# GpSimd's state sums one step later, the gate of the sums moved from DVE to GpSimd, mask loads and additions later, output products half a step earlier

## The chip, the cores and the metric

The kernel runs on one core of one Trainium2 chip. The metric is the device time of one execution in microseconds (us); each number below is either the median of three runs or read from one profiled execution. The engines are called PE (matrix products), DVE (vector), ACT (scalar functions), POOL (GpSimd) and SP (the queue that issues the transfers).

## What is computed

Two blocks of a vision network on 32 images of 56 x 56 positions with 64 channels. Each block adds a mixer and then a mixture of experts to its input:

```
x = x + conv3x3(ln(x))                       # block 0, mixer
t = t + experts(ln(t), 8 experts of 128)     # block 0, tokens
x = x + mamba(ln(x))                         # block 1, mixer (adds its own input too)
t = t + experts(ln(t), 8 experts of 64)      # block 1, tokens
```

An expert's hidden layer is weighted by the router's top two of eight before its output product. The mamba part is a scan over the 56 rows of a column with 16 states for each of 128 inner channels:

```
h = dA_t * h + dBu_t            # for each state s
y = sum over s of h * C_t
y = (y + xc * D_skip) * silu(z)
out = W_out y, then an RMS norm
```

## The kernel before

One image is cut into 8 chunks (two halves of the width, each in groups of 4, 4, 3 and 3 column quadruples; a chunk has 448 or 336 columns in its free dimension). Chunk k takes 16 steps, one per state s, so an image takes 128 steps. A table made by `ticks()` puts every job of the pipeline at a step, in the first half of the step ("early", ahead of the scan) or the second ("late"); a job belongs to stage F, M or B, which work on the next, the present and the last image. Each engine walks through the table and issues its part of each job in that order, so the table sets the order on each queue, and semaphores set the time. The body of the loop over images does all three stages.

In step t = 16 k + s:

- PE broadcasts row s of B into a PSUM bank for step t + 2 (`broadcast`, L1344; three banks, so it waits until DVE has finished the product of step t - 1).
- DVE multiplies that bank by dt*x (L1141), forms the product of step t - 1 with C (`product`, L1131, into one of four buffers of `state`), and scans (L1146).
- POOL adds the product of step t - 1 to the sum `ysum` (`accumulate`, L688). State 0 has no addition of its own: the first addition, in the step of state 1, takes both products.

After the 16 states DVE adds `xc * D_skip` (L1156) and multiplies by the gate `zg` (L1159), the job `post_gate`, in step 2 of the next chunk. PE's `post_out` (L1363) reads the result, for chunk 7 in the same step and else eight or nine steps later. The inputs of the next chunks are made in the same steps: `pre_in` and `pre_silu` (ACT) in step 3, `pre_gate` (DVE, L1098) in step 6, `pre_proj` (PE L1332) in step 7, `pre_log` (ACT L872/L874 and POOL L656) in steps 8 to 11, `pre_dt` (POOL L656, L669, L673) in step 12.

Experts run beside this in windows of 8 steps with 4 or 5 units each (a unit is one expert, or two of the 64-wide ones, on one group of columns): at steps 32, 96, 104 and 112 those of block 1 (tag b), at 40 to 88 those of block 0 (tag f). A unit's jobs are `mask_in` (SP loads its weights for all partitions, L584, once the unit three before has been weighed), `expert_in` (PE L1280, then ACT's gelu L815), `expert_weigh` (POOL multiplies by the weights, L696, once for each half of the width), `expert_out` (PE L1297, waits for the weighing). After a group's last unit ACT copies the sum (`y_copy`, L826), PE turns it (`y_t`, L1307) and DVE adds it (L1092). The last such addition of an image releases `store` (SP L522), behind which SP loads the next image (`load_x`, L516), whose sum DVE forms at once (L960).

## Time and profile before

| what | value |
|---|---|
| median of three runs | 14047.23 us (14040.62 to 14103.23) |
| profiled execution | 14061.96 us, of which its span is 14060.2 us |
| busy share of the span | DVE 77%, POOL 69%, PE 59%, ACT 58%, weight loads 23% |
| granted TensorE clock, mean | 0.71 of full speed |
| DMA queue, share of 16 engines | 45.5% |

The busy shares are means over stages that differ: with and without experts, 448 and 336 columns. Rows are therefore read from one image in the steady loop, from 4091.08 us (its first sum of `xin`) to 4526.57 us (the next one): 435.5 us.

### The profile page before, as it was taken

Reading aid. Unit: us, or ns where it says so; the run is one execution under the profiler, and the core shown is the slowest. Engines: PE = TensorE matmul, PEld = TensorE weight load, DVE = VectorE, ACT = ScalarE, POOL = GpSimd, SP = SyncE. Lnnn points to the kernel's source line nnn. Section 1 sums busy time; section 2 is a strip of 40 time slices with the busy share of each in tenths; the row PEclk is TensorE's granted clock in tenths of the full one; section 3 lists DMA queues with packets and bytes.
Section 4 is the critical chain, followed back from the end, with each engine's and each line's share of the span. In section 5 each row is a group of like instructions: output and inputs, shape, how many; then the busy total and the mean of one; then the engine's idle time right before and its main releaser. Section 6 shows DMA issues by size and latency. Waiting matters only on the chain. (4 is left out here: it accounts for less than half of the span.)

```text
span 14060.2 us, 164603 instructions
## 1 busy us (share of the span) xinstructions
PE 8316.3 (59%) x29383; PEld 3253.3 (23%) x29383; DVE 10775.9 (77%) x16877; ACT 8130.9 (58%) x15252; POOL 9737.1 (69%) x8859
## 2 busy tenths in 40 slices
PE   4566656665555655556555566555665555655555
PEld 2222222222222222222222222222222222222222
DVE  3877777777787777777778777777777787777876
ACT  3565556655556655566555665556655556655564
POOL 4676667676677766677666776667676677766675
PEclk7677667776777767777767767767777677776675
DMA  3454445544445444454444554444544445444453
GB/s 75 109 124 111 107 103 121 121 112 108 109 110 128 113 110 106 110 125 115 111 109 104 127 123 110 108 107 116 124 113 111 107 108 127 114 111 106 109 127 96
DMA packets 993603, 1575.67 MB, mean 112 GB/s; under 512 B 320400, under 2 KB 723008, under 8 KB 992320
## 3 DMA queue, kind: packets, MB, share of 16 engines
q1 hardware_dynamic: 992320, 1562.62, 45.5%
q14 instruction: 973, 7.97, 0.2%
q8 instruction: 310, 5.08, 0.2%
HBM read 1498.01 MB, written 64.23 MB: 111 GB/s over the span
## 5 line engine op out<-in xcount | busy, mean ns | idle before, releaser
L688 POOL TENSOR_TENSOR ysum<-ysum,state 128x448 f32<-128x448 f32 (+1 forms) x3584 | 3648.4, 1018 | 2880.5 <-DVE state L1131 2861.7
L1146 DVE TENSOR_TENSOR_SCAN pB<-dA,pB 128x448 f32<-128x448 f32 (+1 forms) x4096 | 3959.4, 967 | 3.8
L696 POOL TENSOR_TENSOR hid<-hid,mask 128x448 f32<-128x448 f32 (+1 forms) x3072 | 3161.2, 1039 | 86.5 <-ACT hid L815 47.8
L1141 DVE TENSOR_TENSOR pB<-dtx,pB 128x448 f32<-128x448 f32 (+1 forms) x4096 | 2276.3, 556 | 1091.7 <-PE pB L1344 953.0
L1344 PE MATMUL pB<-bc,pickm 128*128 128x448 bf16 (+1 forms) x4096 | 1668.9, 420 | 2271.0 <-DVE state L1131 2230.8
L889 ACT ACTIVATE dA<-dt,A 128x440 f32<-128x440 f32 (+1 forms) x4096 | 2151.9, 603 | 1079.2 <-POOL dt L669 1053.1
L1131 DVE TENSOR_TENSOR state<-pB,rows_b 128x448 f32<-128x448 f32 (+1 forms) x4096 | 2287.0, 558 | 150.7 <-DMA rows_b<-rows_d 133.5
L1297 PE MATMUL pY<-hid,wout_f 128*64 128x448 f32 (+1 forms) x4096 | 1162.3, 655 | 909.0 <-POOL hid L696 905.5
L815 ACT ACTIVATE hid<-pH,hbias_f 128x336 f32<-128x336 f32 (+1 forms) x2048 | 1086.5, 581 | 1025.3 <-PE pH L1280 1019.1
L1344 PEld LDWEIGHTS pB<-bc,pickm 128*128 128x128 bf16 x4096 | 424.7, 107 | 4564.9 <-DVE state L1131 3239.5
L1280 PE MATMUL pH<-dual_f,win_f 64*128 64x448 f32 (+1 forms) x4096 | 1179.0, 659 | 419.3 <-ACT hid L815 411.8
L656 POOL TENSOR_TENSOR lo<-lo,fac 128x448 f32<-128x448 f32 (+1 forms) x768 | 790.3, 1029 | 655.5 <-ACT fac L874 655.3
L815 ACT ACTIVATE hid<-pH,hbias_b 128x336 f32<-128x336 f32 (+1 forms) x1024 | 545.2, 583 | 718.8 <-PE pH L1280 717.7
L718 ACT ACT_TABLE_LOAD x719 | 922.5, 1283 | 13.2
L1092 DVE TENSOR_TENSOR x<-pM,x 112x512 f32<-112x512 f32 (+1 forms) x256 | 159.7, 624 | 828.1 <-PE pM L1307 828.1
L1280 PE MATMUL pH<-dual_b,win_b 64*128 64x336 f32 (+1 forms) x2048 | 669.5, 741 | 207.5 <-ACT hid L815 207.5
L1238 PE MATMUL pY<-cst,cw 128*64 128x336 f32 (+1 forms) x3072 | 673.1, 563 | 169.9 <-ACT square L789 90.5
L1297 PE MATMUL pY<-hid,wout_b 128*64 128x336 f32 (+1 forms) x2048 | 610.1, 685 | 160.2 <-POOL hid L696 158.0
L688 POOL TENSOR_TENSOR ysum<-state 128x448 f32<-128x448 f32 (+1 forms) x256 | 262.0, 1023 | 505.5 <-DVE state L1131 501.6
L1280 PEld LDWEIGHTS pH<-dual_f,win_f 64*128 64x128 f32 x4096 | 373.2, 223 | 950.2 <-ACT hid L815 738.5
L901 ACT ACTIVATE rsq<-pM 112x256 f32<-112x256 f32 (+1 forms) x256 | 90.6, 354 | 865.4 <-PE pM L1363 864.2
L1297 PEld LDWEIGHTS pY<-hid,wout_f 128*64 128x64 f32 x4096 | 239.9, 160 | 1444.3 <-POOL hid L696 1214.2
(177 smaller groups left out, 14353.0 us busy)
## 6 DMA issues: line engine op xcount, KB each, us to landing
rows_b<-rows_d SPq DMA_DIRECT2D x1024, 448.0 KB, 5.0
rows_b<-rows_d SPq DMA_DIRECT2D x1024, 336.0 KB, 4.7
mask<-weights_f_d SPq DMA_DIRECT2D x1024, 224.0 KB, 4.7
mask<-weights_f_d SPq DMA_DIRECT2D x1024, 168.0 KB, 4.4
mask<-weights_b_d SPq DMA_DIRECT2D x512, 224.0 KB, 4.4
mask<-weights_b_d SPq DMA_DIRECT2D x512, 168.0 KB, 3.5
xin<-in_x_dram SPq DMA_DIRECT2D x128, 196.0 KB
residual_d<-x SPq DMA_DIRECT2D x32, 784.0 KB, 4.9
```

The source lines that it names most:

```text
L656: TT(lo[:, :n], lo[:, :n], by[:, :n], ALU.mult).then_inc(sems["dt_product"], 1)
L688: TT(ysum[:, k % 2, :n], before, state[:, t % NST, :n], ALU.add).then_inc(sems["acc_done"], 1)
L696: TT(hid[:, slot, :n], hid[:, slot, :n], mask[:, m, wh, :n], ALU.mult).then_inc(sems["weighed"], 1)
L718: act.preload_act_table_set(tables)
L815: go(hid[:, WH * slot + wh, :n], pH[wh][:, :n], ACT.Gelu, bias=hbias[t][:, e:e + 1]).then_inc(sems["gelu_done"], 1)
L889: go(seqs(dA[:, s, :], n)[:, :, 1:H], seqs(dt[:, :], n)[:, :, 1:H], ACT.Exp, scale=A[:, s:s + 1]).then_inc(sems["decay_done"], 1)
L1131: dve.tensor_tensor(state[:, t % NST, :n], pB[t % BBANKS][:, :n], rows_b[:, t // GS % CSLOTS, r:r + n], ALU.mult).then_inc(sems["g_done"], 1)
L1141: dve.tensor_tensor(h, dtx[:, k % 2, :n], h, ALU.mult).then_inc(sems["dBu_done"], 1)
L1146: dve.tensor_tensor_scan(out=h, data0=dA[:, s, :n], data1=h, initial=0.0, op0=ALU.mult, op1=ALU.add).then_inc(sems["scan_done"], 1)
L1280: i = mm(pH[wh][:, :m], win[t][rs, e * 128:(e + 1) * 128], dual[t][rs, c0:c0 + m], start=True, stop=True)
L1297: i = mm(pY[wh * C:wh * C + C, :m], wout[t][:, e, :], hid[:, slot + wh, :m], start=False, stop=False, skip_group_check=True)
L1344: mm(bank[:, :m], pickm[:, s:s + 1].broadcast_to([128, 128]), bc[:, k % 2, :m], start=True, stop=True).then_inc(sems["B_ready"], 1)
```

## The change

- `accumulate` of step t now stands in step t + 2 on POOL, not t + 1, and state 0 has an addition like the others: `ysum` starts from `xc * D_skip`, which ACT writes in a new job `skip` in step 12 of the chunk before. DVE's `product` waits for the same sum as before, four steps older than its own.
- `post_gate` has one multiplication, on POOL, at the same place of the table (step 2).
- `mask_in` stands a step later in 35 of 48 units.
- `expert_out` stands half a step earlier in all 48 units: two halves of a step behind the unit's last weighing instead of three. `y_copy` moves with it.
- `y_t` of the four groups of tag b stands two steps later (one of them six); those of tag f keep their step.

```diff
+        put(p + 12, st, "skip", k)
...
-            half = max(2 * tick - 2 + ahead, free[-MSLOTS] if len(free) >= MSLOTS else 0)
+            half = max(2 * tick - 2 + ahead, free[-MSLOTS] + 2 if len(free) >= MSLOTS else 0)
...
             free.append(half + 2)
-            half += 2
+            half += 1
             put_half(half + 2, st, "expert_out", *pair)
             if pair[-1] == last[tag]:
                 put_half(half + 3, st, "y_copy", *pair[:2])
-                tick_ = half // 2 + (4 if tag == "f" and pair[1] < NG - 1 else 2)
+                tick_ = (half + 1) // 2 + (2 if (tag, pair[1]) == ("f", NG - 1) else 4)
...
 POOL, accumulate
-                if s == 0:
-                    return
                 n = cols(k)[-1]
                 pool.wait_ge(*nth("g_done", a, t + 1))
-                if s == 1:
-                    pool.wait_ge(*nth("out_copied", a, k - 1))
-                    before = state[:, (t - 1) % NST, :n]
+                if s == 0:
+                    pool.wait_ge(*nth("skip_done", a, k + 1))
                 else:
-                    pool.wait_ge(*nth("acc_done", a, k * (S - 1) + s - 1))
-                    before = ysum[:, k % 2, :n]
-                TT(ysum[:, k % 2, :n], before, state[:, t % NST, :n], ALU.add).then_inc(sems["acc_done"], 1)
+                    pool.wait_ge(*nth("acc_done", a, t))
+                TT(ysum[:, k % 2, :n], ysum[:, k % 2, :n], state[:, t % NST, :n], ALU.add).then_inc(sems["acc_done"], 1)
...
+            def post_gate(body, a, k):
+                n, b = cols(k)[-1], k % 2
+                pool.wait_ge(*nth("acc_done", a, S * (k + 1)))
+                pool.wait_ge(*nth("z_done", a, k + 1))
+                TT(ysum[:, b, :n], ysum[:, b, :n], zg[:, b, :n], ALU.mult).then_inc(sems["y_done"], 1)
             def core(body, a, k, s):
-                if S * k + s:
-                    accumulate(a, S * k + s - 1)
+                if S * k + s >= 2:
+                    accumulate(a, S * k + s - 2)
             def core_tail(body, a):
+                accumulate(a, TICKS_N - 2)
                 accumulate(a, TICKS_N - 1)
...
 ACT
+            def skip(body, a, k):
+                use(LOGS)
+                n, b = cols(k)[-1], k % 2
+                act.wait_ge(*nth("out_copied", a, k - 1))
+                act.wait_ge(*nth("xc_done", a, k + 1))
+                go(ysum[:, b, :n], xc[:, b, :n], ACT.Copy, scale=dskip[:, :]).then_inc(sems["skip_done"], 1)
...
 DVE
-            def post_gate(body, a, k):
-                n, b = cols(k)[-1], k % 2
-                dve.wait_ge(*nth("acc_done", a, (k + 1) * (S - 1)))
-                dve.scalar_tensor_tensor(out=ysum[:, b, :n], in0=xc[:, b, :n], scalar=dskip[:, :], in1=ysum[:, b, :n],
-                                         op0=ALU.mult, op1=ALU.add).then_inc(sems["y_skip"], 1)
-                dve.wait_ge(*nth("y_skip", a, k + 1))
-                dve.tensor_tensor(ysum[:, b, :n], ysum[:, b, :n], zg[:, b, :n], ALU.mult).then_inc(sems["y_done"], 1)
```

Three places show how rows move. On POOL, around step 82 (chunk 5 has begun, the gate of chunk 4 is due), `hid<-hid,mask` is a weighing and `ysum<-state` the first addition of a chunk. Before:

```order
L688 TENSOR_TENSOR ysum<-ysum,state 128x448
L694 REGISTER_ALU
L696 TENSOR_TENSOR hid<-hid,mask 128x336
L694 ISA
L695 ISA
L696 TENSOR_TENSOR hid<-hid,mask 128x336
L681 REGISTER_ALU
L688 TENSOR_TENSOR ysum<-state 128x448
L694 REGISTER_ALU
L696 TENSOR_TENSOR hid<-hid,mask 128x336
```

and of the change:

```order
L685 TENSOR_TENSOR ysum<-ysum,state 128x448
L691 ISA
L692 ISA
L693 TENSOR_TENSOR hid<-hid,mask 128x336
L680 REGISTER_ALU
L685 TENSOR_TENSOR ysum<-ysum,state 128x448
L700 TENSOR_TENSOR ysum<-ysum,zg 128x448
L691 REGISTER_ALU
L693 TENSOR_TENSOR hid<-hid,mask 128x336
```

An addition stands between the two weighings that had none, and the gate stands behind the next addition, ahead of a weighing.

On PE, at the start of chunk 5 (steps 80 and 81), `pH<-dual_f,win_f` is a unit's `expert_in`, `pY<-hid,wout_f` an `expert_out`, `pB<-bc,pickm` a broadcast. Before:

```order
L1280 MATMUL pH0<-dual_f,win_f 128x336
L1280 MATMUL pH1<-dual_f,win_f 128x336
L1277 ISA
L1280 MATMUL pH0<-dual_f,win_f 128x336
L1280 MATMUL pH1<-dual_f,win_f 128x336
L1343 REGISTER_ALU
L1344 MATMUL pB1<-bc,pickm 128x448
L1295 REGISTER_ALU
L1297 MATMUL pY<-hid,wout_f 64x336 x2
```

and of the change:

```order
L1281 MATMUL pH0<-dual_f,win_f 128x336
L1281 MATMUL pH1<-dual_f,win_f 128x336
L1296 REGISTER_ALU
L1298 MATMUL pY<-hid,wout_f 64x336 x2
L1278 ISA
L1281 MATMUL pH0<-dual_f,win_f 128x336
L1281 MATMUL pH1<-dual_f,win_f 128x336
L1344 REGISTER_ALU
L1345 MATMUL pB1<-bc,pickm 128x448
```

The output product went past the broadcast and the second `expert_in`; in the order of the table 21 of the 48 output products of an image pass an `expert_in`, 8 pass a broadcast (6 of them both), and 25 pass neither.

On DVE, near the end of an image, `x3<-pM0,x3` is the last addition of the experts' output, which releases the store. Before (step 122 to step 123):

```order
L1131 TENSOR_TENSOR state<-pB1,rows_b 128x336
L1146 SCALAR_TENSOR_TENSOR pB2<-dA,pB2 128x336
L1117 TENSOR_TENSOR bc<-rest,bc 32x448
L946 REGISTER_ALU
L1092 TENSOR_TENSOR x3<-pM0,x3 112x384
L1140 REGISTER_ALU
L1141 TENSOR_TENSOR pB0<-dtx,pB0 128x336
```

and of the change:

```order
L1130 TENSOR_TENSOR bc<-rest,bc 32x448
L1150 REGISTER_ALU
L1151 TENSOR_TENSOR pB0<-dtx,pB0 128x336
L1141 TENSOR_TENSOR state<-pB2,rows_b 128x336
L1156 SCALAR_TENSOR_TENSOR pB0<-dA,pB0 128x336
L996 TENSOR_REDUCE stat_r<-rsq 112x3
L1150 REGISTER_ALU
L1151 TENSOR_TENSOR pB1<-dtx,pB1 128x336
L1141 TENSOR_TENSOR state<-pB0,rows_b 128x336
L1156 SCALAR_TENSOR_TENSOR pB1<-dA,pB1 128x336
L959 REGISTER_ALU
L1105 TENSOR_TENSOR x3<-pM0,x3 112x384
```

The addition stands two steps later, so three steps of the image are left behind it, not five.

## Rows read from the trace of the kernel before

**Rows 1.** The page: span, busy time of each engine.

```profile
span 14060.2 us, 164603 instructions
...
PE 8316.3 (59%) x29383; PEld 3253.3 (23%) x29383; DVE 10775.9 (77%) x16877; ACT 8130.9 (58%) x15252; POOL 9737.1 (69%) x8859
```

**Rows 2.** Groups by line, one image: busy us, mean ns | idle before us <-releasers.

```profile
L1141 DVE TENSOR_TENSOR pB<-dtx,pB 128x448 f32<-128x448 f32 (+1 forms) x128 | 71.2, 556 | 37.0 <-PE pB L1344 31.7 <-issue 3.5 <-POOL dtx L673 1.3
...
L1092 DVE TENSOR_TENSOR x<-pM,x 112x512 f32<-112x512 f32 (+1 forms) x8 | 5.0, 623 | 23.3 <-PE pM L1307 23.3
...
L688 POOL TENSOR_TENSOR ysum<-ysum,state 128x448 f32<-128x448 f32 (+1 forms) x112 | 114.1, 1019 | 92.0 <-DVE state L1131 91.6
L656 POOL TENSOR_TENSOR lo<-lo,fac 128x448 f32<-128x448 f32 (+1 forms) x24 | 24.9, 1040 | 20.1 <-ACT fac L874 20.1
...
L889 ACT ACTIVATE dA<-dt,A 128x440 f32<-128x440 f32 (+1 forms) x128 | 67.3, 603 | 33.8 <-POOL dt L669 29.5 <-DVE pB L1146 4.2
```

**Rows 3.** Instructions on `ysum` alone, stretches with one gate each: length, busy (count).

```profile
4095.00:4103.00 8.00, 1.37 (x6) 1.30 (x6) 4.13 (x2) 1.40 (x2) 0.50 0.19 60
4156.00:4161.00 5.00, 0.00 (x0) 0.00 (x0) 1.40 (x2) 1.13 (x1) 1.00 0.30 93
4217.00:4222.00 5.00, 0.00 (x0) 0.00 (x0) 1.48 (x2) 0.89 (x1) 0.65 0.27 69
...
sum 42.00, PE 1.37 PEld 1.30 DVE 18.81 POOL 9.26; mean PE 0.17 PEld 0.16 DVE 2.35 POOL 1.16
```

**Rows 4.** In order of time, the gate of chunk 7: start, duration, instruction [idle before].

```profile
4098.12 3.38 DVE L1159 TENSOR_TENSOR ysum<-ysum,zg 128x336 f32<-128x336 f32 x1
...
4108.25 0.63 DVE L1141 TENSOR_TENSOR pB<-dtx,pB 128x448 f32<-128x448 f32 x1 [2.10 <-PE pB L1344]
...
4097.68 3.45 POOL L626 TENSOR_TENSOR xh_f<-xin,stat_c 112x1792 f32<-112x1792 f32 x1
...
4101.63 1.61 PE L1363 MATMUL pM<-woutm,ysum 128*112 128x128 f32 x6 [6.63 <-DVE ysum L1159]
```

**Rows 5.** In order of time, ACT's last sigmoid and DVE's `pre_gate`, two chunks.

```profile
4392.02 0.47 ACT L848 ACTIVATE xc<-xc 128x336 f32<-128x336 f32 x1
...
4393.87 0.54 DVE L1098 SCALAR_TENSOR_TENSOR xc<-pM,dcb,xc 128x336 f32<-128x336 f32 x1
...
4441.50 0.47 ACT L848 ACTIVATE xc<-xc 128x336 f32<-128x336 f32 x1
...
4446.40 0.54 DVE L1098 SCALAR_TENSOR_TENSOR xc<-pM,dcb,xc 128x336 f32<-128x336 f32 x1
```

**Rows 6.** Waits of one image, longest first: us in total, times, longest.

```profile
DVE lg L1045 <- PE pM L1257: 5.9, 1, 5.9
...
PE pY L1297 <- POOL hid L696: 35.3, 13, 5.6
```

**Rows 7.** Steps 46 to 53: length, busy PE, PEld, DVE, ACT, POOL; clock, DMA.

```profile
4266.00:4293.00 27.00, 18.80 (x62) 5.26 (x62) 18.40 (x32) 17.41 (x31) 26.70 (x27) 0.81 0.70 155
```

**Rows 8.** In order of time, step 48: weighing on POOL, `expert_in` on PE.

```profile
4275.47 2.23 POOL L696 TENSOR_TENSOR hid<-hid,mask 128x448 f32<-128x448 f32 x2
...
4276.81 1.84 PE L1280 MATMUL pH<-dual_f,win_f 64*128 64x448 f32 x4
```

**Rows 9.** In order of time, step 43: PE turns the first group of tag b.

```profile
4261.05 0.65 PE L1307 MATMUL pM<-ident,ychan 128*112 128x128 f32 x4 [1.39 <-ACT ychan L826]
```

**Rows 10.** In order of time, end of the image: last addition, store, next load.

```profile
4507.26 0.56 DVE L1092 TENSOR_TENSOR x<-pM,x 112x384 f32<-112x384 f32 x1 [2.48 <-PE pM L1307]
...
4509.56 0.50 DVE L1141 TENSOR_TENSOR pB<-dtx,pB 128x336 f32<-128x336 f32 x1
...
4511.15 0.48 DVE L1141 TENSOR_TENSOR pB<-dtx,pB 128x336 f32<-128x336 f32 x1
...
4526.57 2.02 DVE L960 TENSOR_REDUCE stat_c<-xin 112x28 f32<-112x1792 f32 x1 [4.72 <-DMA xin<-in_x_dram]
...
4516.38 3.79 SPq L516 DMA_DIRECT2D xin<-in_x_dram  x4
```

More of the change, by code:

```diff
@@ L394, in build @@
                   "dt_abs", "dt_relu", "dt_exp", "dt_done",
-                  "dtx_done", "y_skip", "y_done", "out_copied", "r_squared", "r_summed"):
+                  "dtx_done", "skip_done", "y_done", "out_copied", "r_squared", "r_summed"):
             sem(n, NCH)
@@ L400, in build @@
             sem(n, NCH * 4)
-        sem("acc_done", NCH * (S - 1))
+        sem("acc_done", TICKS_N)
         for n in ("misc_ready0", "misc_ready1", "h_ready", "gelu_done", "weighed", *(f"bias_loaded{n}" for n in range(2)),
@@ L696, in expert_weigh @@
                 TT(hid[:, slot, :n], hid[:, slot, :n], mask[:, m, wh, :n], ALU.mult).then_inc(sems["weighed"], 1)
+            def post_gate(body, a, k):
[3 more added lines that the diff above has]
+                TT(ysum[:, b, :n], ysum[:, b, :n], zg[:, b, :n], ALU.mult).then_inc(sems["y_done"], 1)
             def core(body, a, k, s):
-                if S * k + s:
-                    accumulate(a, S * k + s - 1)
+                if S * k + s >= 2:
+                    accumulate(a, S * k + s - 2)
             def core_tail(body, a):
+                accumulate(a, TICKS_N - 2)
                 accumulate(a, TICKS_N - 1)
             parts = dict(ln2=ln2, ln5=ln5, rms2=rms2, ln_add=ln_add, mamba_add=mamba_add, pre_log=pre_log, pre_dt=pre_dt,
-                         expert_weigh=expert_weigh, core=core, core_tail=core_tail)
+                         expert_weigh=expert_weigh, post_gate=post_gate, core=core, core_tail=core_tail)
             iterations(pool, lambda body: run_jobs(body, parts))
@@ L905, in _ @@
                          route=route, weights_t=weights_t, expert_in=expert_in, y_copy=y_copy, pre_in=pre_in, pre_silu=pre_silu, pre_proj=pre_proj,
-                         pre_log=pre_log, pre_mid=pre_mid, decay=decay, post_out=post_out)
+                         pre_log=pre_log, pre_mid=pre_mid, decay=decay, skip=skip, post_out=post_out)
             def part(body):
@@ L1123, in product @@
                 n, old = cols(k)[-1], t - NST
-                if old >= 0:
-                    dve.wait_ge(*nth("acc_done", a, old // S * (S - 1) + max(old % S, 1)))
-                else:
-                    dve.wait_ge(*nth("acc_done", a, old % S - (S - 1)))
+                dve.wait_ge(*nth("acc_done", a, old + 1))
                 dve.wait_ge(*nth("scan_done", a, t + 1))
@@ L1150, in core_tail @@
                 product(a, TICKS_N - 1)
[L1152 to L1159 removed]
             parts = dict(ln1=ln1, ln4=ln4, rms1=rms1, post_sum=post_sum, cstack=cstack, mstack=mstack, conv_t=conv_t, route=route,
                          y_t=y_t, pre_gate=pre_gate, pre_split=pre_split,
[L1163 removed]
+                         pre_parts=pre_parts, core=core, core_tail=core_tail)
             iterations(dve, lambda body: run_jobs(body, parts))
```

1 line of the change is left out of this document (removed).

## The prediction

> **What bounds the kernel now.** I read the page first: DVE is busy for 10775.9 of 14060.2 us, POOL for 9737.1, PE and ACT for less [rows 1]. No engine is full, so the question is what DVE waits for. The groups of one steady image (435.5 us) say it: DVE waits 31.7 us for PE's broadcasts and 23.3 us for the turned output of the experts, L1092 [rows 2]. POOL for its part waits 91.6 us for DVE's product, always ahead of an addition [rows 2]. That is the tie that the change loosens: the weighings that stand behind an addition on POOL come late, PE's output products wait for weighings (35.3 us [rows 6]), and the broadcasts stand behind these products on PE.
>
> The second thing to see is how little room DVE has in the chunks with experts. ACT ends the sigmoid at 4392.02 + 0.47 = 4392.49 [rows 5] and DVE starts `pre_gate` at 4393.87, so DVE comes last by 1.4 us. A gain of more than that on DVE ahead of it meets another chain: output product and `expert_in` on PE, gelu, table load, decays and `pre_in` on ACT. In the next chunk the room is 4446.40 - 4441.97 = 4.4 us. The five gaps of this image's chunks with experts on both sides (steps 54, 70, 86, 102, 118), read in the same way, are 1.1, 2.9, 1.4, 4.4 and 3.2 us; these rows show the third and the fourth. At three more (steps 6, 22, 38) other waits decide.
>
> **The gate.** Per image DVE loses 16 instructions, 18.81 us on `ysum` in eight stretches [rows 3]: 4.13, 1.40 and 1.48 at steps 2, 18 and 34, and 18.81 - 7.01 = 11.8 for the five others, 2.4 on average.
> - Step 2: kept whole, 4.1 us. It is also waited for: PE's `post_out` stands 6.63 us for the gate, and behind it come `pre_in` and the broadcast for which DVE then waits 2.10 us [rows 4]. With the gate on POOL directly behind its first addition, I take these 2.1 us too.
> - Step 18: kept, 1.4 us. Step 34: lost, since DVE stands 5.9 us for the logits there [rows 6], which it would then await longer.
> - The five others: kept up to the gap and up to their mean: 1.1 + 2.4 + 1.4 + 2.4 + 2.4 = 9.7 us.
>
> Of step 2 the 3.38 us are a wait rather than work: the multiplication starts at 4098.12 while POOL's L626 runs from 4097.68 to 4101.13, and ends 0.37 us behind it [rows 4]. The Trainium skill has the rule (SBUF — State Buffer, Who interferes with whom): a DVE instruction with two SBUF inputs and a GpSimd instruction that reads SBUF exclude each other for its whole length. The trace agrees in this place. By that rule the whole 18.8 us leave DVE and no more than what the rows show comes back; by the row alone a part of the 3.38 might be the operation's own, and then POOL would have it.
>
> **What POOL and ACT take on.** POOL gets 8 additions (state 0) and 8 multiplications per image of about 1.02 us, as its L688 has [rows 2]: 16.3 us. They fall into steps 2 of the chunks, where POOL waits for DVE (91.6 us an image [rows 2], which the later sums free), so I cost them at nothing. Without that cover it is 2.0 us a chunk; where POOL is busy 26.70 of 27.00 us [rows 7] there is none, and what is then late are weighings, until POOL next waits for ACT's `fac` (20.1 us an image [rows 2]). ACT gets eight `skip`, in step 12, where it waits for `dt` (29.5 us [rows 2]); bounded by its `dA` activations (603 ns [rows 2]) they are 4.8 us, in that cover nothing. They use the table set that the decays behind them need, so no table load is added.
>
> **Sums one step later.** DVE's product still waits for a sum four steps older than itself; POOL does it one step nearer the need. That leaves two steps, enough as long as POOL lags by less than about 4 us; bounds 0 and 2 us a chunk in stretches as full [rows 7]; I take 0. Its gain is that weighings are no longer tied to DVE's last product. Where POOL is full (rows 7) this changes nothing, since the same instructions stand between ACT's `fac` and the weighing. I take 0 here as well; the upper bound is part of the 35.3 us [rows 6].
>
> **Output products earlier.** 21 of 48 pass an `expert_in`. At step 48 the second pair of weighings starts at 4275.47 and ends at 4277.70, and PE starts the `expert_in` that is passed at 4276.81 [rows 8]: it would be 0.9 us later, and with it gelu and the broadcast. Most of the others pass where the weighing is long done. I take 0.9 us at four chunk starts, -3.6 us; bounds: 0, if POOL is earlier, and 2.7 us (35.3/13 [rows 6]) at six places, -16.
>
> **Mask loads later.** SP issues them when the unit three before is weighed; one step later lets row loads pass. Bounds 0 and a wait of one step, 2 us, in a few units; I take 0.
>
> **Later additions.** At step 43 PE waits 1.39 us to turn the output [rows 9], and this would go: +1.4 us. At the image's end a cost: the last addition starts at 4507.26 after 2.48 us of waiting, and 19.3 us later, at 4526.57, DVE starts the sum of the next `xin`, having waited 4.72 us for it; the load is issued at 4516.38 behind the store [rows 10]. Without the wait but two steps later (a step is 4511.15 - 4509.56 = 1.6 us) the addition comes 3.2 - 2.48 = 0.7 us later, the 19.3 us follow it unchanged, and DVE's wait for `xin` grows by some 3 us: -0.7 us.
>
> **Sum.** 4.1 + 2.1 + 1.4 + 9.7 - 3.6 + 1.4 - 0.7 = 14.4 us an image, 461 us for 32, off the profiled 14061.96 us (0.1% above the median of 14047.23): 13,600 us, 3.2% faster.
>
> **The rivals.**
> - *The room is no limit.* If POOL, untied, weighs earlier, the PE and ACT chain shortens too, and then the gates count whole (18.8), with the 2.1 us of step 5 and a third of the 35.3 us [rows 6] and of L1092's 23.3 us [rows 2]: 18.8 + 2.1 + 11.8 + 7.8 = 40.5 us, 12,770; with half of that beyond the gates, some 13,080. For it speaks that POOL's waits for DVE are the longest of all; against it the stretch in which POOL does not wait [rows 7].
> - *Only the chunk without experts gains.* The five gates go into longer waits for PE: 14.4 - 9.7 = 4.7 us, 13,910.
> - *POOL becomes the bound: slower.* Each of the five boundaries with experts gets 2.0 us more on a full POOL [rows 7]; products, now ahead of `expert_in` and broadcasts, pass that on to PE and DVE. With this loss x at each of five places the sum is 14.4 + 3.6 - 5x; it turns at x = 3.6 us. One wait as long as today's longest, 5.6 us [rows 6], at each gives -10 us an image, 14,380. Against it: POOL's additions lose their 91.6 us of waiting. The Trainium skill's rule is on this side (GPSIMD Engine Reference, Engine selection: elementwise with two inputs belongs on VectorE, GpSimd taking about twice as long). Here the trace does not agree: beside POOL the gate's 16 instructions took 18.81/16 = 1.18 us each on DVE [rows 3], POOL's additions 1.02 us [rows 2].
> - *The change doesn't do what it says.* If DVE still waits where it did and only the gates' place changes, it is the second rival.
>
> **How the numbers follow.** Forecast, 13,450 to 13,800: 0.48. Room no limit, below 13,450: 0.22. Little gain, 13,800 to 13,990: 0.13. Nothing either way: 0.08. Slower: 0.09. The range 13,150 to 13,950 leaves out the far end of the first rival and the slow cases; the forecast's own is 13,450 to 13,800. A change of 0.5% (70 us) is what a measurement of this kernel can tell from none. Faster by more 0.82, within 0.09, slower 0.09.
>
> **What would show it.** Right: DVE's busy time falls by about 640 us; POOL's grows by about 520 while its waits for L1131 fall to a fraction; the row of step 5 has no wait; the wait for `xin` is longer than 4.72 us. Wrong: POOL idle unchanged, or PE's total wait for `hid` above 35.3 us an image, or DVE's product waiting for POOL's `ysum`.

## The result and the profile after

The changed kernel took 13,941 us (median of 4 runs, 13,934 to 13,950) against 14,057 for the kernel before: a ratio of 0.991, with a 95% interval of 0.9892 to 0.9929. That is 116 us or 3.6 us an image, where 3.2% and 14.4 us were forecast. The sign was right and the time lies inside the range, but the gain is a quarter of the forecast.

The page of the changed kernel, its span and the busy time of each engine (answers to [rows 1]):

```profile
span 13944.2 us, 162466 instructions
...
PE 8407.0 (60%) x29383; PEld 3280.4 (24%) x29383; DVE 10190.9 (73%) x16365; ACT 8267.2 (59%) x15508; POOL 10170.1 (73%) x9371
```

DVE lost 585 us of work and POOL gained 433, near the forecast of 640 and 520. So the work moved as planned. But DVE's idle time rose from 14,060.2 - 10,775.9 = 3,284 us to 13,944.2 - 10,190.9 = 3,753: 469 of the 585 us came back as waiting.

Groups by line of one steady image of the changed kernel, 4065.81 to 4495.86 us (busy us, mean ns | idle before us, what ended it; answers to [rows 2]), and behind the last gap a wait of that image (us, times, longest; answers to [rows 6]):

```profile
L1141 DVE TENSOR_TENSOR state<-pB,rows_b 128x336 f32<-128x336 f32 (+1 forms) x128 | 71.7, 560 | 5.4 <-POOL ysum L685 4.0 <-DMA rows_b<-rows_d 0.8
L1151 DVE TENSOR_TENSOR pB<-dtx,pB 128x448 f32<-128x448 f32 (+1 forms) x128 | 71.6, 560 | 43.6 <-PE pB L1345 39.3 <-issue 2.6 <-POOL dtx L674 1.2
...
L1105 DVE TENSOR_TENSOR x<-pM,x 112x512 f32<-112x512 f32 (+1 forms) x8 | 5.0, 625 | 17.1 <-PE pM L1308 17.1
...
L685 POOL TENSOR_TENSOR ysum<-ysum,state 128x336 f32<-128x336 f32 (+1 forms) x128 | 130.4, 1019 | 62.7 <-DVE state L1141 61.5
...
L657 POOL TENSOR_TENSOR lo<-lo,fac 128x448 f32<-128x448 f32 (+1 forms) x24 | 24.4, 1018 | 39.6 <-ACT fac L879 39.6
...
PE pY L1298 <- POOL hid L693: 41.5, 18, 6.0
```

POOL was untied in part: its wait for DVE's product fell from 91.6 to 61.5 us, not to a fraction, and its wait for ACT's `fac` doubled from 20.1 to 39.6. DVE's wait for broadcasts rose from 31.7 to 39.3. Two signs that the prediction had named for being wrong came: PE waits 41.5 us an image for `hid`, above 35.3, and DVE's product now waits for POOL's `ysum` (4.0 us; over the whole run 113.0, before 0.8).

**Where an image gained and lost.** The table is worked out from the traces: the time from DVE's `pB<-dtx` of one step to that of the next, summed over a stretch of steps, mean of 25 images; e1 to e13 are runs described further down. The first column is the kernel before in us; the others are differences from it. The gates of chunks 2 to 6 stand at steps 50, 66, 82, 98 and 114.

| steps | before | changed | output products old (e1) | code only (e3) | five gates out (e12) | five gates out, masks later (e13) |
|---|---|---|---|---|---|---|
| 0-7 | 34.2 | -2.3 | -2.4 | -5.0 | 0.0 | +0.1 |
| 8-23 | 54.8 | -1.8 | -2.0 | -2.1 | +0.2 | +0.2 |
| 24-31 | 40.8 | +2.1 | +2.2 | +2.0 | -0.1 | 0.0 |
| 32-47 | 60.0 | -1.6 | -0.5 | +1.3 | -0.6 | -0.6 |
| 48-63 | 48.0 | +2.2 | -0.4 | +1.3 | +0.9 | -2.4 |
| 64-79 | 49.1 | -2.6 | -2.4 | -0.4 | -0.4 | -2.8 |
| 80-103 | 76.0 | +0.3 | +0.3 | 0.0 | -0.1 | +0.2 |
| 104-127 | 70.9 | 0.0 | -2.9 | -2.4 | -0.7 | -1.6 |
| image | 433.8 | -3.7 | -8.1 | -5.2 | -0.7 | -6.8 |

In the changed kernel the beginning of the image gained, and the steps 48 to 127, where five gates were to give 9.7 us, gained nothing in sum.

**The gate at step 2** is the part that came as forecast. In order of time, changed kernel (answers to [rows 4]):

```profile
4070.38 0.89 POOL L700 TENSOR_TENSOR ysum<-ysum,zg 128x336 f32<-128x336 f32 x1
...
4077.46 0.63 DVE L1151 TENSOR_TENSOR pB<-dtx,pB 128x448 f32<-128x448 f32 x1 [0.96 <-PE pB L1345]
...
4071.40 1.62 PE L1364 MATMUL pM<-woutm,ysum 128*112 128x128 f32 x6 [1.67 <-POOL ysum L700]
```

The gate takes 0.89 us on POOL, and PE waits for it 1.67 us, not 6.63. In the table step 2 alone is 4.1 us shorter. At step 5 DVE still waits 0.96 us, so of the 2.10 there nearly half is left.

**The output product at step 48.** PE, ACT and DVE of the changed kernel in order of time (answers to [rows 8]):

```profile
4246.77 1.76 PE L1298 MATMUL pY<-hid,wout_f 128*64 128x448 f32 x4 [0.87 <-POOL hid L693]
4248.46 1.87 PE L1281 MATMUL pH<-dual_f,win_f 64*128 64x448 f32 x4
4251.59 1.02 PE L1281 MATMUL pH<-dual_f,win_f 64*128 64x448 f32 x4 [1.26 <-ACT hid L820]
4252.54 0.32 PE L1345 MATMUL pB<-bc,pickm 128*128 128x336 bf16 x1
...
4250.37 1.16 ACT L820 ACTIVATE hid<-pH,hbias_f 128x448 f32<-128x448 f32 x2 [7.67 <-PE pH L1281]
...
4252.90 0.51 DVE L1151 TENSOR_TENSOR pB<-dtx,pB 128x336 f32<-128x336 f32 x1 [5.27 <-PE pB L1345]
```

The product waits for its weighing and runs, and only then comes the `expert_in`. Gelu, the next `expert_in` and the broadcast follow in a row, and DVE stands 5.27 us for the broadcast. Before the change the `expert_in` started 4276.81 - 4273.89 = 2.9 us after DVE's step 48 began; now it is 4248.46 - 4242.90 = 5.6. Of the 2.7 us between them 0.87 are the wait that was forecast, and most of the rest is the product's own 1.76 us on PE, which the prediction left out.

**The end of the image** (answers to [rows 10]; SP's store is L523, its load L517):

```profile
4477.77 0.56 DVE L1105 TENSOR_TENSOR x<-pM,x 112x384 f32<-112x384 f32 x1 [0.43 <-PE pM L1308]
...
4495.86 2.02 DVE L973 TENSOR_REDUCE stat_c<-xin 112x28 f32<-112x1792 f32 x1 [7.17 <-DMA xin<-in_x_dram]
...
4478.51 3.21 SPq L523 DMA_DIRECT2D out_dram<-x  x4
...
4487.18 2.82 SPq L517 DMA_DIRECT2D xin<-in_x_dram  x4
```

As forecast, the addition hardly waits any more (0.43 for 2.48 us) and the sum waits longer (7.17 for 4.72).

### The profile page after: what moved, and what is told of

It reads as the page before. It is cut to its first block and busy times, and to the rows that moved or that the text cites. A ratio compares the mean times of both kernels' runs of the same rounds, so it can differ in the third digit from the quotient of the medians.

```text
span 13944.2 us, 162466 instructions
## 1 busy us (share of the span) xinstructions
PE 8407.0 (60%) x29383; PEld 3280.4 (24%) x29383; DVE 10190.9 (73%) x16365; ACT 8267.2 (59%) x15508; POOL 10170.1 (73%) x9371
## 5 line engine op out<-in xcount | busy, mean ns | idle before, releaser
L685 POOL TENSOR_TENSOR ysum<-ysum,state 128x448 f32<-128x448 f32 (+1 forms) x4096 | 4180.7, 1021 | 1954.3 <-DVE state L1141 1909.7
L1141 DVE TENSOR_TENSOR state<-pB,rows_b 128x448 f32<-128x448 f32 (+1 forms) x4096 | 2293.7, 560 | 158.5 <-POOL ysum L685 113.0
L1298 PE MATMUL pY<-hid,wout_f 128*64 128x448 f32 (+1 forms) x4096 | 1229.6, 690 | 1040.0 <-POOL hid L693 1037.1
L1281 PE MATMUL pH<-dual_f,win_f 64*128 64x448 f32 (+1 forms) x4096 | 1224.7, 683 | 310.9 <-ACT hid L820 302.0
L1214 PE MATMUL pM<-ident,xh_f 112*128 112x112 f32 x1344 | 281.8, 363 | 400.8 <-POOL xh_f L633 347.1
```

Source lines behind the costliest of these rows:

```text
L685: TT(ysum[:, k % 2, :n], ysum[:, k % 2, :n], state[:, t % NST, :n], ALU.add).then_inc(sems["acc_done"], 1)
L1141: dve.tensor_tensor(state[:, t % NST, :n], pB[t % BBANKS][:, :n], rows_b[:, t // GS % CSLOTS, r:r + n], ALU.mult).then_inc(sems["g_done"], 1)
L1281: i = mm(pH[wh][:, :m], win[t][rs, e * 128:(e + 1) * 128], dual[t][rs, c0:c0 + m], start=True, stop=True)
L1298: i = mm(pY[wh * C:wh * C + C, :m], wout[t][:, e, :], hid[:, slot + wh, :m], start=False, stop=False, skip_group_check=True)
```

## The experiments

Each run has its own kernel before on the same chip; ratios are to it, with their 95% intervals. A difference between two of these kernels is the difference of their ratios times 14,050 us.

### First round: code and table apart (e1 to e4)

Theory A: output products that wait now stand ahead of other work on PE. Theory B: at the boundaries with experts the gates are lost anyway.

e1: the changed kernel with output products at their old step.

```diff
-            half += 1
+            half += 2
             put_half(half + 2, st, "expert_out", *pair)
...
-                tick_ = (half + 1) // 2 + (2 if (tag, pair[1]) == ("f", NG - 1) else 4)
+                tick_ = half // 2 + (2 if (tag, pair[1]) == ("f", NG - 1) else 4)
```

> The changed kernel with the output products (and their copies) back at their old place, three halves of a step behind the weighing; the turns of tag b and everything else stay as changed. Theory A (an output product that waits for its weighing now stands ahead of an expert_in, so PE delivers the next hidden layer and the broadcast later): in the changed trace steps 48 to 55 take 2.3 us an image more than before and steps 80 to 87 1.1 us more; both come back, so about 3.4 us an image, 110 us in all, 13,830, and the broadcast of step 50 waits about 1.3 us again instead of 6.0. Theory B (at the boundaries with experts POOL is full and PE and ACT are the chain, whatever the order on PE; the gate's time went into that): within 0.3% of the changed kernel's 13,941, and the wait of step 50 stays above 4 us.

Measured: 13,804 us, 0.9822 (0.9808 to 0.9835). The earlier output products cost 0.0088, or 124 us: 3.9 us an image. The same place in e1, in order of time:

```profile
4203.96 0.46 PE L1345 MATMUL pB<-bc,pickm 128*128 128x336 bf16 x1
4204.35 1.87 PE L1281 MATMUL pH<-dual_f,win_f 64*128 64x448 f32 x4
4206.14 1.76 PE L1298 MATMUL pY<-hid,wout_f 128*64 128x448 f32 x4
...
4209.14 0.51 DVE L1151 TENSOR_TENSOR pB<-dtx,pB 128x336 f32<-128x336 f32 x1 [3.00 <-PE pB L1345]
```

The `expert_in` directly follows the broadcast, the product behind it waits for nothing, and DVE's wait is 3.00 instead of 5.27 us. The second place is step 112, where the product passes an `expert_in` and the two `mstack` transposes for which DVE waits. First the changed kernel in order of time, then the wait of that DVE line over the whole run, changed and e1:

```profile
4443.14 1.39 PE L1298 MATMUL pY<-hid,wout_b 128*64 128x336 f32 x4 [4.49 <-POOL hid L693]
4444.46 1.49 PE L1281 MATMUL pH<-dual_b,win_b 64*128 64x336 f32 x4
4445.88 1.76 PE L1214 MATMUL pM<-ident,xh_f 112*128 112x112 f32 x8
...
4447.67 2.53 DVE L1025 COPY mst<-pM 64x448 f32<-64x448 f32 x4 [7.57 <-PE pM L1214]
```

```profile
L1025 DVE COPY mst<-pM 64x448 f32<-64x448 f32 (+1 forms) x256 | 143.7, 561 | 198.5 <-PE pM L1214 195.9
```

```profile
L1025 DVE COPY mst<-pM 64x448 f32<-64x448 f32 (+1 forms) x256 | 144.2, 563 | 98.8 <-PE pM L1214 96.2
```

PE stands 4.49 us for a weighing with the transposes behind it. This place is worth 195.9 - 96.2 = 100 us of DVE's waits; in the table, steps 104 to 127 lose 2.9 us and steps 48 to 63 lose 2.6 us by the earlier products, while steps 32 to 47 and 64 to 79 gain 1.3.

e2: the changed kernel with the turns of tag b at their old steps.

```diff
-                tick_ = (half + 1) // 2 + (2 if (tag, pair[1]) == ("f", NG - 1) else 4)
+                tick_ = (half + 1) // 2 + (4 if tag == "f" and pair[1] < NG - 1 else 2)
```

> The changed kernel with the turn and addition of the experts' output of tag b back at their old steps (two steps earlier, one of them six). Theory A: the later turn saved DVE's wait at step 42 (5.4 us before, 2.9 us changed at step 44) but moved the last addition of an image two steps back, and with it store, load and the next sum, whose wait went from 5.0 to 7.6 us. Undone, steps 40 to 47 lose some 2 us, the image's end and step 0 win some 2 us: within 0.3% of the changed kernel. Theory C (the image's end alone decides, since the transfers behind the last addition are a chain that nothing covers, while the wait at step 42 moves to the next place): 2 us an image faster, 64 us, 13,877.

Measured: 14,015 us, 0.9969 (0.9958 to 0.998). Both expectations fell: the later turns are worth 0.0059, 83 us or 2.6 us an image. By steps, undoing them wins 3.1 us in steps 0 to 7 and loses 2.5 in steps 32 to 47, 1.7 in 104 to 127 and 0.5 in 48 to 63. This holds beside the earlier output products; e5 shows the same move without them.

e3: code alone, with the whole table as before (the edits of e1 and e2 and that of e5 together).

> Only the sums one step later, the gate on POOL and the start of the sum on ACT; mask loads, output products and turns stand where they stood before the change. Theory A (the earlier output products ate the gain): faster than the changed kernel, about 3.4 us an image, 13,830. Theory B (the gates at the boundaries with experts are lost in the chain over PE and ACT by themselves): as the changed kernel, 13,900 to 13,960. The prediction's terms of the gates alone, 17.3 us an image, would give 13,490.

Measured: 13,904 us, 0.9892 (0.9876 to 0.9907), 4.7 us an image for terms that were to give 17.3. Theory B holds for this kernel: in the table the steps 48 to 103 lose 0.9. Its cause, the chain over PE and ACT, is not the whole one: DVE waits 263.1 us over the run for rows, 133.5 before.

e4: the table alone, with the code of before.

> The kernel before with the three moves of the table alone: mask loads a step later, output products half a step earlier, the turns of tag b later; gates and sums as before. Theory A: slower than before by what the output products cost, about 3 us an image less 2 us at steps 40 to 47 plus 2 us at the image's end: 14,150. Theory B: within 0.3% of before, 14,010 to 14,090. The prediction's terms for these moves, 0.9 x 4 lost, 1.4 won, 0.7 lost, would be 2.9 us an image, 14,150.

Measured: 14,250 us, 1.0138 (1.0123 to 1.0154), 194 us slower, more than any expectation. The moves of the table cost without the code (by steps 2.9 us in steps 0 to 7, 2.2 in 48 to 63 and 1.8 in 104 to 127, while 32 to 47 gain 1.5), and the code alone gave little more than a quarter of its forecast.

### Second round: what is the room at the boundaries (e5 to e8)

e5: e1 with the mask loads at their old step.

```diff
-            half = max(2 * tick - 2 + ahead, free[-MSLOTS] + 2 if len(free) >= MSLOTS else 0)
+            half = max(2 * tick - 2 + ahead, free[-MSLOTS] if len(free) >= MSLOTS else 0)
```

> The faster version of the first round (the change with output products at their old place, 13,804) with the mask loads also back at their old step. Theory M (a mask load waits on SP's queue for an old unit's weighing, and the row loads behind it come late once DVE is ahead): DVE's wait for rows, 263 us over the run in the kernel with the code change alone and under 64 us in the changed kernel, returns to about 260, and the time to about 13,900. Rival: the turns of tag b alone made the difference between 13,904 and 13,804, and this kernel is within 0.2% of 13,804.

Measured: 13,876 us, 0.9888 (0.9873 to 0.9902): the mask loads' move is worth 0.0066, 93 us. DVE's wait for rows is 257.8 us over the run, in e1 it is 56.8. Theory M holds: what I had costed at nothing is 2.9 us an image. e5 and e3 differ by the later turns of tag b alone, and the two are the same (0.9888 and 0.9892): with output products and mask loads at their old steps the later turns give nothing that can be told from zero, where e2 had 2.6 us an image.

e6: e1 with only those 27 output products earlier that pass no `expert_in`; PASSING lists the other 21.

```diff
-            half += 2
+            half += 2 if tuple(pair) in PASSING else 1
...
```

> The faster version with 27 of the 48 output products half a step earlier, those that pass no expert_in on PE; the 21 that pass one stay at their old place. Theory A (what costs is the passing: an expert_in, and with it gelu and a broadcast, waits behind a product that waits for its weighing): as the faster version, 13,780 to 13,830. Rival A2 (any output product that stands earlier holds PE up until its weighing ends, whatever it passes): 27/48 of the 137 us, some 77 us slower, 13,880.

Measured: 13,785 us, 0.9812 (0.98 to 0.9825), not to be told from e1. It is the passing that costs.

e7: e1 without the gate on POOL; whoever waited for it waits for the last sum.

```diff
-                TT(ysum[:, b, :n], ysum[:, b, :n], zg[:, b, :n], ALU.mult).then_inc(sems["y_done"], 1)
...
-                pe.wait_ge(*nth("y_done", a, k + 1))
+                pe.wait_ge(*nth("acc_done", a, S * (k + 1)))
```

> The faster version with the multiplication by the gate left out (the output isn't gated), so POOL has 8 instructions of about 1.0 us less in an image. Theory P (POOL is what ends last at the five boundaries with experts, and its new work took what DVE saved): 5 to 8 us an image faster, 13,550 to 13,640. Theory C (there the chain over PE and ACT ends last, POOL has cover): only step 2, where PE waits for the gate, gives about 1 us an image, 13,770 to 13,804.

Measured: 13,784 us, 0.9818 (0.9805 to 0.983), as e1. So the gate on POOL costs nothing in sum, and POOL did not eat the gain. By steps it does cost something behind step 2: without it steps 0 to 7 are 1.6 us shorter, but steps 8 to 23 are 1.6 us longer.

e8: e1 with idle work back on DVE at the five boundaries.

```diff
+            def post_gate(body, a, k):
+                n = cols(k)[-1]
+                if 2 <= k <= 6:
+                    for m in range(2):
+                        dve.wait_ge(*nth("junked", a, 2 * (k - 2) + m))
+                        dve.tensor_tensor(junk[:, :n], win["f"][:, :n], win["f"][:, 512:512 + n], ALU.mult).then_inc(sems["junked"], 1)
```

> The faster version with two more multiplications of the gate's size on DVE at step 2 of the chunks 3 to 7, where the gate of the chunk before stood at the five boundaries with experts; they compute nothing that is used. Theory C (DVE has cover there: what it is spared it waits for PE's broadcast instead): at most 1.5 us an image slower, 13,804 to 13,850. The prediction's step (the gates there count up to the gap ahead of the pre_gate, 9.7 us an image): 310 us slower, 14,110.

Measured: 14,159 us, 1.008 (1.0067 to 1.0092), 362 us above e1. Theory C fell as I had put it, but the run doesn't measure the gate's price either, because these instructions took far longer than the gate had. DVE and POOL of e8 in order of time (the trace has 7.36 us for the first of the two and 0.51 for the second):

```profile
4300.14 7.90 DVE L1166 TENSOR_TENSOR junk<-win_f 128x336 f32<-128x336 f32 x2
...
4306.00 1.14 POOL L695 TENSOR_TENSOR hid<-hid,mask 128x448 f32<-128x448 f32 x1
4308.95 0.90 POOL L687 TENSOR_TENSOR ysum<-ysum,state 128x336 f32<-128x336 f32 x1 [1.82 <-DVE state L1143]
```

Two instructions took 7.90 us, and ended 0.90 us after POOL's first pause, at 4307.14. Over the run the ten took 821.5/32 = 25.7 us an image, of which 362/32 = 11.3 came through: DVE has cover for about half of it.

### Third round: the image's end, and the later sums (e9 to e11)

e9: e1 with the turn of the last group of tag b two steps earlier.

```diff
-                tick_ = half // 2 + (2 if (tag, pair[1]) == ("f", NG - 1) else 4)
+                tick_ = half // 2 + (2 if (tag, pair[1]) in (("f", NG - 1), ("b", NG - 1)) else 4)
```

> The faster version with the turn of the image's last group of tag b back at its old step, two steps earlier; the three other groups stay later. Theory E (the last addition starts the chain addition, store, load, sum, which nothing covers): the wait for the loaded image falls from 7.6 us to about 5, step 0 gains some 3 us, the turn's own wait costs 1.2 to 2.4 us again: 0.6 to 1.8 us an image, 13,745 to 13,785. Rival: both ends are equal and the time stays within 0.1% of 13,804.

Measured: 13,799 us, 0.980 (0.9783 to 0.9818), runs from 13,744 to 13,810. This is inconclusive: the interval overlaps that of e1. Steps 0 to 7 gained 2.9 us, and the rest lost as much.

e10: e1 with the next image's load ahead of the store.

```diff
     put(0, "F", "load_x")
+    put(118, "F", "load_next")
...
-    for stages, start, stop in (("F", -1, 0), ("FM", 0, 1), ("FMB", 1, 2), ("FMB", 2, IMAGES - 1),
+    for stages, start, stop in (("F", -1, 0), ("FM", 0, 1), ("FMB", 1, 2), ("FMB", 2, IMAGES - 2), ("FMB", IMAGES - 2, IMAGES - 1),
...
             def load_x(body, a):
+                if isinstance(a, int) and a == 0:
+                    load_image(a)
+
+            def load_next(body, a):
+                if not (isinstance(a, int) and a == IMAGES - 1):
+                    load_image(a + 1)
+
+            def load_image(a):
```

> The faster version with the load of the next image issued at step 118 of the image before, ahead of the store instead of behind it (the last round of the loop is written out apart so that no image beyond the last is loaded). Theory E: DVE's wait for the loaded image, 7.6 us, goes whole: 31 x 7.6 = 236 us, 13,570. Rival F (the sum of the new image starts earlier, but its next steps wait for ACT, PE and POOL at the places after it): half of it or less, 13,690 and up.

Measured: 13,583 us, 0.9658 (0.9645 to 0.967), 230 us below e1, where Theory E said 236. DVE and SP of e10 in order of time (L526 is the load, L532 the store):

```profile
3926.86 4.33 SPq L526 DMA_DIRECT2D xin<-in_x_dram  x4
...
3946.20 3.25 SPq L532 DMA_DIRECT2D out_dram<-x  x4
...
3956.45 1.99 DVE L982 TENSOR_REDUCE stat_c<-xin 112x28 f32<-112x1792 f32 x1
```

The sum waits for nothing. The wait for the loaded image was 226.2 us over the run in e1, and nearly all of it came through: that chain had no cover. In the kernel before it held DVE for 152.1 us, and in the changed one for 228.8.

e11: e1 with POOL's sums one step behind the product again.

```diff
-                if S * k + s >= 2:
-                    accumulate(a, S * k + s - 2)
+                if S * k + s:
+                    accumulate(a, S * k + s - 1)
...
```

> The faster version with POOL's additions of the products back at their old step (one step behind the product, not two); gate on POOL and start of the sum on ACT stay. The prediction's step (the later sums neither cost nor gain by themselves): 13,804 within 0.2%. Rival G (POOL tied to DVE's last product again, so weighings and with them output products and broadcasts come late): POOL's wait for products grows from 1,881 to about 3,300 us over the run, and the time by 100 us or more, to 13,900.

Measured: 13,810 us, 0.982 (0.9797 to 0.9843), runs from 13,744 to 13,867. POOL's wait for products grew from 1,881 us to 2,705 and the time did not: in sum the later sums neither cost nor give, within some 1 us an image, as the prediction had it. They do shift time from one stretch to another: against the kernel before, e11 is 0.1 us shorter in steps 8 to 23 and in steps 24 to 31 alike, where e1 has 2.0 us less and 2.2 us more. The long wait on which the first rival rested was time that POOL had to spare.

### Fourth round: the failing term by itself (e12 to e16)

e12: the kernel before, `xc * D_skip` and gate of chunks 2 to 6 left out on DVE; no job is moved, and whoever waited for these gates waits for the last sum.

```diff
             def post_gate(body, a, k):
+                if 2 <= k <= 6:
+                    return
...
```

> The kernel before with DVE's gate (both instructions) left out for the chunks 2 to 6, so at the five boundaries with experts the output is neither given its skip nor gated; nothing is put on POOL or ACT and no job is moved. It is the prediction's term of 9.7 us an image by itself: 310 us faster, 13,740. Theory B2 (behind each of these gates there are broadcasts that come 0.9 to 1.6 us after DVE would want them, and row loads that stand behind a blocked mask load; so what DVE is spared it waits at the next steps): at most 1.5 us an image, 14,000 to 14,060.

Measured: 14,043 us, 0.999 (0.9981 to 0.9999). The term that was to give 310 us gives 14. DVE has 10,775.9 - 10,396.8 = 379 us less work over the run and is idle 360 us more: it waits 138 us more for broadcasts, 120 for rows and 96 for the turned output. In order of time at steps 51 and 53 (SP below: L586 mask loads, L558 row loads):

```profile
4276.54 0.51 DVE L1143 TENSOR_TENSOR pB<-dtx,pB 128x336 f32<-128x336 f32 x1 [0.59 <-PE pB L1348]
4278.28 0.51 DVE L1133 TENSOR_TENSOR state<-pB,rows_b 128x336 f32<-128x336 f32 x1 [1.23 <-DMA rows_b<-rows_d]
...
4283.94 0.51 DVE L1133 TENSOR_TENSOR state<-pB,rows_b 128x336 f32<-128x336 f32 x1 [1.30 <-DMA rows_b<-rows_d]
...
4267.77 4.25 SPq L586 DMA_DIRECT2D mask<-weights_f_d  x4
4272.14 0.53 SPq L558 DMA_DIRECT2D rows_b<-rows_d  x1
4273.85 4.25 SPq L586 DMA_DIRECT2D mask<-weights_f_d  x4
4278.21 0.53 SPq L558 DMA_DIRECT2D rows_b<-rows_d  x1
```

Each row load stands on SP behind mask loads, for which SP waits 150.4 us an image until weighings end. The one of 4272.14 lets DVE go on 6.1 us later, at 4278.28, and that of 4278.21 at 4283.94, 5.7 us later.

e13: the same with the mask loads one step later (the reverse of e5's edit).

> The same five gates left out of the kernel before, and the mask loads one step later as in the change. The prediction: as the run before it, 13,740, since it gave the mask loads nothing. Theory B2: with the row loads let past, the broadcasts alone are the limit, and the room is 1.6, 1.1, 0.9 us at the first three boundaries and the gate at most at the others: 3 to 5 us an image, 13,890 to 13,950.

Measured: 13,856 us, 0.986 (0.9845 to 0.9875), 183 us below e12. The groups by line over the whole run, e12 and then e13:

```profile
L1133 DVE TENSOR_TENSOR state<-pB,rows_b 128x448 f32<-128x448 f32 (+1 forms) x4096 | 2297.3, 561 | 274.7 <-DMA rows_b<-rows_d 253.6 <-POOL ysum L690 4.6
L1143 DVE TENSOR_TENSOR pB<-dtx,pB 128x448 f32<-128x448 f32 (+1 forms) x4096 | 2287.1, 558 | 1251.5 <-PE pB L1348 1090.8 <-issue 105.8 <-POOL dtx L675 41.2
```

```profile
L1133 DVE TENSOR_TENSOR state<-pB,rows_b 128x448 f32<-128x448 f32 (+1 forms) x4096 | 2295.4, 560 | 76.9 <-DMA rows_b<-rows_d 61.2
L1143 DVE TENSOR_TENSOR pB<-dtx,pB 128x448 f32<-128x448 f32 (+1 forms) x4096 | 2287.9, 559 | 1345.4 <-PE pB L1348 1182.0 <-issue 98.6 <-POOL dtx L675 51.9
```

The wait for rows fell by 253.6 - 61.2 = 192 us and the time by 183, while the wait for broadcasts rose by 91 and other waits fell. The gain exceeds what Theory B2 expected. The granted clock of PE rose as well: over steps 48 to 63 and 64 to 79 it has a mean of 0.85 and 0.83, in e12 of 0.81 and 0.78 (1 is 2.4 GHz, 0.5 the lower level, 1.2 GHz), and PE is busy 8,081.2 us for 8,287.8 with the same matmuls. Some of the 183 us may be the clock's; no run separates it. At step 51 of e13, in order of time:

```profile
4232.95 0.50 DVE L1133 TENSOR_TENSOR state<-pB,rows_b 128x336 f32<-128x336 f32 x1
...
4225.12 0.53 SPq L558 DMA_DIRECT2D rows_b<-rows_d  x1
```

The row load goes out 7.8 us ahead of the product that needs it, and DVE does not wait.

e14: e1 with the broadcast at the end of a step's first half, in the first eight steps of a chunk.

```diff
-        late[t].append(("M", "spread", *step))
+        if t % S < 8 and t >= 32:
+            early[t].append(("M", "spread", *step))
+        else:
+            late[t].append(("M", "spread", *step))
```

> The faster version (13,804) with PE's broadcast at the end of the first half of a step, not at the end of the second, in the first eight steps of each chunk from step 32 on; expert_in, output products and others of the second half stand behind it. Theory H (at the boundaries DVE waits because the broadcast stands behind expert_in and output products on PE): DVE's wait for the broadcasts, 1,221 us over the run, falls by 300 us or more and the time by 100 us or more, to 13,700 or less. Rival (PE's products are then late instead, and through gelu, weighing and the next broadcasts the same time comes back): within 0.3%, or slower.

Measured: 13,793 us, 0.9816 (0.9803 to 0.983), as e1: the rival. First a group of e14 by line, then one row of its waits (us, times, longest):

```profile
L1154 DVE TENSOR_TENSOR pB<-dtx,pB 128x448 f32<-128x448 f32 (+1 forms) x4096 | 2286.2, 558 | 914.3 <-PE pB L1348 827.0 <-POOL dtx L677 48.1 <-issue 24.5
```

```profile
PE pB L1348 <- DVE state L1144: 2663.3, 1126, 14.6
```

DVE waits 394 us less for broadcasts than in e1 (1,221.3), but PE waits 416 us more for DVE (2,247.1 in e1). DVE waits elsewhere instead, 140 us more for the turned output (883.6 for 744.1) and 108 more ahead of `rest` (118.9 for 11.2). This order on PE wins nothing; the wait goes around.

e15: e6 and e10 together.

> The version with the 21 output products that pass an expert_in at their old place, together with the load of the next image ahead of the store. Both theories: the gains add, 13,785 less 235 us, 13,550; were they one gain taken twice, 13,780.

Measured: 13,490 us, 0.9599 (0.9586 to 0.9612). The gains add up and a little more: e6 and e10 together would make 13,785 - 230 = 13,555, and the 65 us beyond that are not explained. This is the fastest version: 4.0% below the kernel before, 3.1% by ratio below the changed one.

e16: the kernel before with the mask loads one step later, alone.

> The kernel before with the mask loads one step later, nothing else. Prediction's term: 0, 14,050. Theory J (the row loads behind a blocked mask load matter only once DVE is ahead; without the gates' removal DVE waits just 133 us for rows over the run): at most 2 to 3 us an image, 13,960 to 14,050. Rival (the mask loads' move is worth its 197 us by itself, with or without the gates): 13,860.

Measured: 14,026 us, 0.9984 (0.9974 to 0.9994): 22 us. So with e12 and e13: the mask loads alone 0.16%, the five gates alone 0.10%, both 1.40%. Theory J holds. Each of the two hides behind the other. With the mask loads moved, as they are in the change, the five gates are worth 0.0124, or 174 us: 5.4 us an image (e13 against e16).

## Why the prediction was wrong

**The step that failed: "The five others: kept up to the gap and up to their mean", 9.7 us an image.** Alone it is worth 0.4 us (14/32, e12), with the mask loads moved 5.4 (e13 against e16), and in the changed kernel nothing is left of that, because the earlier output products cost as much in the same steps (48 to 127: -5.4 us in e1, -0.1 changed). I had read the room at one place, the `pre_gate` [rows 5], four steps behind the gate. In between DVE takes three broadcasts and three rows of C, and these had less room than the `pre_gate`, or none. The trace before showed it, in order of time behind the gate of chunk 2 (DVE, then SP's row load for step 51), in rows that the prediction leaves out:

```profile
4282.81 1.32 DVE L1156 SCALAR_TENSOR_TENSOR ysum<-xc,dskip,ysum 128x336 f32<-128x336 f32 x1
4284.17 1.32 DVE L1159 TENSOR_TENSOR ysum<-ysum,zg 128x336 f32<-128x336 f32 x1
...
4285.83 0.49 DVE L1131 TENSOR_TENSOR state<-pB,rows_b 128x336 f32<-128x336 f32 x1
...
4289.08 0.51 DVE L1141 TENSOR_TENSOR pB<-dtx,pB 128x336 f32<-128x336 f32 x1 [0.41 <-PE pB L1344]
4290.65 0.51 DVE L1131 TENSOR_TENSOR state<-pB,rows_b 128x336 f32<-128x336 f32 x1 [1.06 <-DMA rows_b<-rows_d]
...
4279.06 0.53 SPq L556 DMA_DIRECT2D rows_b<-rows_d  x1
```

The rows for step 51 landed at 4285.42 by the trace, and DVE's product of that step started at 4285.83: a room of 0.41 us for a gate of 2.64 (1.32 + 1.32). At step 53 DVE already waited 0.41 us for a broadcast and 1.06 us for rows. Without this gate (e12) DVE waits 0.59 + 1.23 us at step 51, where it had not waited, and 0.71 + 1.30 at step 53: 2.4 of the 2.64 us are back before the `pre_gate`.

**Mask loads later: "I take 0".** This was the other half of the same mistake. I saw that the move lets row loads pass, but looked for what it costs, not for whom the row loads hold up. Without the five gates it is worth 183 us (e13 against e12), beside the code change 93 us (e1 against e5); with the gates on DVE 22 us.

**Output products earlier: -3.6 us.** The mechanism was right, it is the passing (e6); that the sum agrees (3.9 us, e1) is luck. I had spread it over four chunk starts at 0.9 us, without the product's own 1.76 us on PE; it is 2.6 us in steps 48 to 63 and 2.9 us around step 112, and 1.3 us come back elsewhere. In steps 48 to 63 the granted clock fell as well, to a mean of 0.76 from 0.80 in e1; no run separates its share. At step 112 the product passes the `mstack` transposes as well, which I had not priced.

**Gate at step 2: 4.1 us** came whole. **Its wake, 2.1 us:** about 0.6 us in the mean of the images, and the image shown above has 1.1. The gate on POOL holds back the rest: without it steps 3 to 7 are 2.0 us shorter still (e7), though not the image. **Step 18: 1.4 us:** 0.2 in the mean: DVE has 1.4 us less work there and waits 1.1 us more for the next transposed output, ahead of L1035. **Step 34, lost:** as forecast.

**Later additions: +1.4 - 0.7 us.** A net gain of 0.7 was forecast; it is 2.6 beside the earlier output products (e2), and nothing to be told from zero without them (e5 against e3). The wait at the image's end grew as forecast.

**What POOL and ACT take on, 0; sums one step later, 0.** Right in sum (e7 for POOL's gate, e11 for the sums). The eight `skip` on ACT and POOL's eight additions of state 0 were not tried alone.

**Not foreseen:** with the later sums steps 24 to 31 take 2.1 us more and steps 8 to 23 some 2 us less (e11, with the sums at their old step, has neither). Hardly a wait changed in steps 24 to 31: DVE is idle 0.1 us longer there and busy 2.05 us longer, which is 2.4 us more at `bc<-rest` and 0.4 less in sum at the other lines. What changed is the length of DVE's instructions that read two tiles of SBUF while POOL is at work. In order of time, changed kernel, DVE and POOL:

```profile
4155.64 4.19 DVE L1130 TENSOR_TENSOR bc<-rest,bc 32x336 bf16<-32x336 f32 x1
...
4156.24 3.21 POOL L627 TENSOR_TENSOR xh_f<-x,stat_t 112x1792 f32<-112x1792 f32 x1
```

This line has a mean of 1.18 us and takes 4.19 here beside POOL's 3.21. Which instructions meet changes with a shift between the two engines: that the later sums bring the 2.1 us is shown by e11, that they are such meetings is read from the trace alone.

**The rivals.** The time is near that of "Only the chunk without experts gains" (13,910). Its words, that the five gates go into longer waits for PE, are a part of it: the row loads took the gates in the code, and the moved output products took what the mask loads gave back. Against the first rival e11 speaks, and e7 against POOL as the bound. The 1.18 us that the prediction set against POOL's 1.02 have DVE's waits for POOL in them: the shortest of the gate's multiplications on DVE took 0.51 us.

## What to carry to other kernels

Before an instruction on the busiest engine is costed at its duration, read each of the next steps' inputs on that engine, the transfers too, and take the smallest margin: a margin at one later place says nothing of the places before it. Two covers can lie over one gain, so that each edit alone measures as next to nothing (0.16% and 0.10%) and both together give 1.40%; an edit without effect isn't yet one without worth. In a queue that runs in order, moving an instruction that waits costs what it passes, so move just those that pass nothing that others wait for, and keep loads that nothing precedes ahead of stores that wait (230 us here).

## What the runs showed of the hardware

Two multiplications on DVE with two SBUF inputs took 7.90 us while POOL ran its additions and weighings back to back, and were done 0.90 us after POOL's first pause began (e8): the first took 7.36 us, the second, in the pause, 0.51. Over the run they had a mean of 2.57 us, where the gate's two had 1.37 and 1.15 in the kernel before. The Trainium skill has the exclusion (SBUF — State Buffer, Who interferes with whom): a DVE instruction with two SBUF inputs contends with a GpSimd instruction that reads SBUF. The trace agrees, and in e8 the wait lasted over a row of POOL's instructions, not one. On POOL the same gate took 1.02 us and cost no time in sum (e7).

The Trainium skill's rule for such work (GPSIMD Engine Reference, Engine selection) is VectorE, with GpSimd about twice as slow. Where neither engine waits the trace agrees: a multiplication of two 128x336 tiles took 0.51 us on DVE (the second one above) and 0.90 us on POOL (the gate at 4303.20, both e8). Beside a busy POOL the waits decide, and here the gate was better off on POOL.
